# A six-layer block on one core: the first mixture of experts sent in two halves of eight token tiles, before the ranks are counted

**Trace summary.** How to read it: one execution, slowest core, us unless ns; L and a number is a source line. 1 busy time by engine, 2 the same in 40 slices (tenths; PEclk the granted TensorE clock), 3 DMA queues, 4 the chain that set the end, 5 groups by cost and what they waited for, 6 DMA issues and landing times.

```text
span 650.5 us, 13502 instructions
## 1 busy us (share of the span) xinstructions
PE 517.7 (80%) x4921; PEld 394.3 (61%) x4925; DVE 344.1 (53%) x1109; ACT 244.5 (38%) x522; POOL 196.4 (30%) x293
## 2 busy tenths in 40 slices
PE   3786999558884899688888999899958577799960
PEld 1455777445472899544756666666634476699960
DVE  3744388642750233274536666757673265566672
ACT  4746354353010665555523343334314123233310
POOL 5411022330045000651103333323227440407513
PEclk9997799758565999897999999999976587799985
DMA  8994000000002961110500111011102331134322
GB/s 288 267 323 133 1 2 1 2 1 1 0 26 75 99 74 35 50 29 2 196 2 2 11 26 17 3 18 18 18 9 41 102 73 33 46 110 128 100 73 78
DMA packets 117743, 40.87 MB, mean 63 GB/s; under 512 B 76880, under 2 KB 115152, under 8 KB 116944
## 3 DMA queue, kind: packets, MB, share of 16 engines
q1 hardware_dynamic: 114464, 33.52, 22.0%
q0 software_dynamic: 3072, 6.30, 3.4%
q10 hardware_dynamic: 144, 0.19, 0.1%
HBM read 23.68 MB, written 16.32 MB: 61 GB/s over the span
## 4 chain that ended last, share of the span: by engine, by line
PE 62%; DVE 15%; ACT 6%; issue 6%; POOL 6%; DMA 4%; SPq 0%; POOLq 0%; DVEq 0%; ACTq 0%
PE bank L1517 8%; PE bank L1533 4%; PE bank L1378 4%; PE bank L1161 3%; PE bank L1335 3%; PE bank L1283 3%; PE bank L1272 3%; PE bank L1440 3%; PE bank L1426 3%; PE bank L1320 3%; DVE first_max_of L1979 2%; PE bank L1361 2%; PE bank L1234 2%; POOL slot_rows L707 2%; PE bank L1177 2%
## 5 line engine op out<-in xcount | busy, mean ns | idle before, releaser
L973 ACT ACTIVATE score_room<-bank 128x1152 f32<-128x1152 f32 (+1 forms) x43 | 48.3, 1124 | 103.4 <-PE bank L1429 103.4
L740 POOL TENSOR_SCALAR_AFFINE_SELECT score_room<-score_room 128x256 f32<-128x256 f32 x128 | 48.0, 407 | 123.2 <-ACT score_room L973 123.1
L1517 PE MATMUL bank<-sel_room 128*128 128x128 f32 x424 | 62.2, 293 | 1.5 <-issue 1.5
L1517 PEld LDWEIGHTS bank<-sel_room 128*128 128x128 f32 x424 | 55.8, 205 | 3.9 <-issue 1.7
L1966 DVE TENSOR_REDUCE first_max_of<-bank 128x3 f32<-128x384 f32 (+1 forms) x43 | 23.9, 556 | 51.6 <-PE bank L1381 51.6
L762 POOL DMA_INDIRECT w_room<-part_outputs,f_rows x32 | 31.2, 975 | 41.4 <-DMA part_outputs<-sel_room 32.6
L754 POOL DMA_INDIRECT part_rows<-XN,f_rows x32 | 31.4, 983 | 40.5 <-DVE f_rows L1929 32.3
L1533 PE MATMUL bank<-ctxT,h_room 128*128 x212 | 36.3, 297 | 8.7 <-DVE h_room L2033 8.5
L1017 ACT ACTIVATE h_room<-bank 128x256 f32<-128x256 f32 x53 | 20.4, 384 | 56.6 <-PE bank L1517 56.5
L1979 DVE TENSOR_REDUCE first_max_of<-bank 128x3 f32<-128x768 f32 (+1 forms) x43 | 40.6, 944 | 0.0
L1533 PEld LDWEIGHTS bank<-ctxT,h_room 128*128 128x128 f32 x212 | 30.3, 206 | 10.7 <-issue 10.1
(11 more groups left out here) (303 smaller groups left out, 1193.6 us busy)
## 6 DMA issues: line engine op xcount, KB each, us to landing
w_room<-in_w SPq DMA_DIRECT2D x2, 2048.0 KB, 11.5
part_outputs<-sel_room SPq DMA_DIRECT2D x11, 256.0 KB, 2.3
scan_room<-in_w SPq DMA_DIRECT2D x1, 2048.0 KB, 8.7
part_rows<-OV SPq DMA_DIRECT2D x2, 960.0 KB, 9.4
w_room<-part_rows SPq DMA_DIRECT2D x6, 256.0 KB, 4.3
slot_rows<-OV SPq DMA_DIRECT2D x1, 1472.0 KB, 16.2
part_rows<-OV SPq DMA_DIRECT2D x1, 1472.0 KB, 7.5
score_room<-slot_rows SPq DMA_DIRECT2D x5, 256.0 KB, 4.3
```

The source lines that it names most:

```text
L740: last = pool.affine_select(cells, cells, [[0, 2], [1, P]], ALU.is_ge, 0.0, base=0, channel_multiplier=-1)
L973: act.activation(pT[:, v % RING, 0:n, :], banks(3, n)[:, :, 0:CUT], ACT.Exp, scale=-float(AD) ** -0.5).then_inc(e_p, 1)
L1517: last = pe.matmul(ps[n % 2][:, k * P:(k + 1) * P], w12_now[:, n % 2, k * P:(k + 1) * P], turned, start=True, stop=True)
```

**Old kernel.**

- median of 3 runs: 652.21 us (650.21 to 664.25)
- profiled execution: 652.19 us, span 650.5 us
- PE busy: 517.7 us (80%)
- DVE busy: 344.1 us (53%)
- ACT busy: 244.5 us (38%)
- POOL busy: 196.4 us (30%)
- PE granted clock, 40 slices of 16.3 us, tenths: 9997799758565999897999999999976587799985
- PE busy, 40 slices, tenths: 3786999558884899688888999899958577799960

**Computes.**

```python
x = x + _L0_attn_ref(_layernorm(x), ...)      # gated scan
x = x + _L0_xattn_ref(_layernorm(x), ctx, ctx, ...)   # decay attention, 4 heads of 32
x = x + _L0_ffn_ref(_layernorm(x), waff, W1, b1, W2, b2, threshold)   # the first mixture
x = x + _L1_attn_ref(...)                     # gated scan
x = x + _L1_xattn_ref(...)                    # causal attention, 16 heads of 8
x = x + _L1_ffn_ref(...)                      # top-2 mixture

def _L0_ffn_ref(inputs, waff, W1, b1, W2, b2, affinity_threshold):
    aff = (inputs . waff) / (|inputs| |waff| + 1e-09)
    cap = clip(floor(S * sigmoid(aff.mean() - affinity_threshold)), 4, S)
    tcr = one_hot(argmax(softmax(aff)), E)              # one expert per token
    ranks = argsort(argsort(-aff, axis=1), axis=1)      # in its sequence, per expert
    masks = moveaxis(tcr * (ranks < cap), -1, 0)
    def body(acc, expert):
        W1e, b1e, W2e, b2e, me = expert
        h = gelu((inputs * me[..., None]) @ W1e + b1e)
        return acc + (h @ W2e + b2e)
    return sum of body over the 8 experts      # a token that an expert does not take still adds gelu(b1e) @ W2e + b2e
```

**Patch.** The tokens of the first mixture are sent in two parts of eight tiles with 15 slots each (30 slots instead of 23), all of them by their largest affinity, so that no rank is needed for the sending. The ranks are counted inside the loop over the slots, one tile per slot in the first 16, and only choose the row that is gathered back: the token's own, or one shared row that holds the output of a row of zeros. The shares of the other experts are added in each slot by one more product with 8 rows. `gelu(b1) @ W2` is computed ahead of the decay attention. Chunks 1 and 2 are normed within that attention. The scores of the decay attention use copies of the keys that are zero outside the head's 32 features, written by GpSimd, and so 128 rows instead of 32.

```diff
-C_SLOTS = T + E - 1
-C_GROUPS = -(-C_SLOTS // CT)
-C_ZERO = C_SLOTS * P
+C_PARTS = (range(0, T // 2), range(T // 2, T))
+C_TILES = T // 2
+C_PART_SLOTS = C_TILES + E - 1
+C_PART_GROUPS = -(-C_PART_SLOTS // CT)
+C_SLOTS = len(C_PARTS) * C_PART_SLOTS
+C_GROUPS = len(C_PARTS) * C_PART_GROUPS
+C_ZERO = C_PART_SLOTS * P
...
+        head_keys = [QM[:]] + [scan_room[:, i, :].rearrange("p (h s) -> p h s", h=NH) for i in range(5)]
...
-        EARLY = 1
+        EARLY = 2
...
+            for h in range(len(C_PARTS)):
+                sp.dma_start(xg_d[h].rearrange("(t p) d -> p t d", p=P), zero_row.unsqueeze(1).to_broadcast([P, C_PART_SLOTS, P])).then_inc(c_zero, 16)
...
-            sp.wait_ge(c_sent, 16 * (T - 2))
-            sp.wait_ge(c_last_sent, 16 * 2)
             for g in range(C_GROUPS):
-                t0, t1 = group_rows(g)
-                sp.dma_start(xg[:, t0:t1, :], xg_d[t0 * P:t1 * P].rearrange("(t p) d -> p t d", p=P)).then_inc(slot_load[g], 16)
+                if g % C_PART_GROUPS == 0:
+                    sp.wait_ge(c_sent[g // C_PART_GROUPS], 16 * C_TILES)
+                if g == C_GROUPS - 1:
+                    sp.wait_ge(c_xt, 1)
+                sp.dma_start(c_rows_of(g), c_dram(xg_d, g)).then_inc(slot_load[g], 16)
+                if g == C_PART_GROUPS - 1:
+                    sp.wait_ge(c_zout, 1)
+                    for h in range(len(C_PARTS)):
+                        sp.dma_start(y_d[h][C_ZERO:C_ZERO + 1], zero_out[0:1, :]).then_inc(c_zrow, 16)
...
+            def spread_keys(b):
+
+                if b >= len(head_keys):
+                    pool.wait_ge(b_sc, NH * (b - len(head_keys) + 1))
+                for h in range(NH):
+                    last = pool.tensor_scalar(head_keys[b % len(head_keys)][:, h, :], ctxT[:, b * S:(b + 1) * S], col("head")[:, h:h + 1],
+                                              None, ALU.mult)
+                last.then_inc(b_keys, 1)
...
             for b in range(B):
+                if b + KEYS_AHEAD < B:
+                    spread_keys(b + KEYS_AHEAD)
                 if chunk_behind(b + 1) is not None:
                     rstd_of(chunk_behind(b + 1))
+                if b == B - 1:
+                    rstd_of(EARLY)
                 pool.wait_ge(pow_asked, b + 1)
                 pool.tensor_tensor(hv[:], hv2[:], power[:, 0:1].to_broadcast([P, 2 * NH]), ALU.pow).then_inc(pow_done, 1)
-            for c in range(EARLY, C):
-                rstd_of(c)
-            pool.wait_ge(c_sq, T)
-            pool.tensor_tensor(xnm[:], xsq[:], power[:, 1:2].to_broadcast([P, T]), ALU.pow).then_inc(pow_done, 1)
-
-            pool.wait_ge(c_zero, 32)
-            pool.wait_ge(c_rows, 1)
-            for t in range(T):
-                pool.indirect_dma_start(out=xg_d, out_offset=bass.IndirectOffsetOnAxis(ap=to_row[:, t:t + 1], axis=0),
-                                        in_=XN[:, t, :], in_offset=None).then_inc(c_sent if t < T - 2 else c_last_sent, 16)
...
+            for part in C_PARTS:
+                at = slice(part.start, part.stop)
+                pool.wait_ge(c_sq, part.stop)
+                pool.tensor_tensor(xnm[:, at], xsq[:, at], power[:, 1:2].to_broadcast([P, C_TILES]), ALU.pow).then_inc(pow_done, 1)
+
+            pool.wait_ge(c_zero, 16 * len(C_PARTS))
+            for h, part in enumerate(C_PARTS):
+                pool.wait_ge(c_rows, h + 1)
+                for t in part:
+                    pool.indirect_dma_start(out=xg_d[h], out_offset=bass.IndirectOffsetOnAxis(ap=to_row[:, t:t + 1], axis=0),
+                                            in_=XN[:, t, :], in_offset=None).then_inc(c_sent[h], 16)
...
+            def slots_are_stored(h):
+                for g in range(h * C_PART_GROUPS, (h + 1) * C_PART_GROUPS):
+                    pool.wait_ge(slot_stored[g], 16)
+                pool.wait_ge(c_from, h + 1)
...
+            pool.wait_ge(c_zrow, 16 * len(C_PARTS))
+            slots_are_stored(0)
+            for c in range(2):
+                fetch_tokens(c, range(CT))
+            slots_are_stored(1)
+            for c in range(2):
+                fetch_tokens(c + 2, range(CT - 1))
+                rstd_of(c)
+                fetch_tokens(c + 2, range(CT - 1, CT))
...
+            for e in range(E):
+                last = act.activation(gz[:, e, :, e], small[:, COLS["b1"][0] + FK * e:COLS["b1"][0] + FK * e + FK], ACT.Gelu)
+            last.then_inc(c_gb, 1)
...
+            def copy_routes(c):
+                act.wait_ge(c_turn, c + 1)
+                act.activation(affT[:, c * CW:(c + 1) * CW], ps[6][0:E, :], ACT.Copy)
+                act.activation(ohT[:, c * CW:(c + 1) * CW], ps[7][0:E, :], ACT.Copy).then_inc(c_turned, 1)
+
+            for c in range(C - 1):
                 next_layer(c)
-
-            act.wait_ge(pool_const, 1)
-            for e in range(E):
-                last = act.activation(gz[:, e, :, e], small[:, COLS["b1"][0] + FK * e:COLS["b1"][0] + FK * e + FK], ACT.Gelu)
-            last.then_inc(c_gb, 1)
-
-            for c in range(C):
-                act.wait_ge(c_turn, c + 1)
-                act.activation(affT[:, c * CW:(c + 1) * CW], ps[2 + 2 * (c % 2)][0:E, :], ACT.Copy)
-                act.activation(ohT[:, c * CW:(c + 1) * CW], ps[3 + 2 * (c % 2)][0:E, :], ACT.Copy).then_inc(c_turned, 1)
+            copy_routes(0)
+            next_layer(C - 1)
+            for c in range(1, C):
...
+            pe.wait_ge(a_add, C)
+            pe.wait_ge(c_gb, 1)
+            pe.wait_ge(s_w2, 16)
+            for e in range(E):
+                for k in range(FK):
+                    last = pe.matmul(A_OUT[0:E, 0:D], gz[:, e, k, :], w2[:, e, k, :], start=(e == 0 and k == 0),
+                                     stop=(e == E - 1 and k == FK - 1))
+            last.then_inc(c_g0, 1)
...
-                pe.matmul(sk[:, 0:S], ctxT[row, i0:i0 + P], xt[row, i0:i0 + S], start=True, stop=True)
-                pe.matmul(sk[:, S:CUT], ctxT[row, i0 + P:i0 + S], xt[row, i0 + P:i0 + S], start=True, stop=True).then_inc(b_sc, 1)
+                pe.matmul(sk[:, 0:S], keys[:, 0:P], xt[:, i0:i0 + S], start=True, stop=True)
+                pe.matmul(sk[:, S:CUT], keys[:, P:S], xt[:, i0 + P:i0 + S], start=True, stop=True).then_inc(b_sc, 1)
...
+            def affinities(h):
+                for t in C_PARTS[h]:
+                    if t % CT == 0:
+                        pe.wait_ge(xnt_ready, 2 * C + t // CT + 1)
+                    at = (t - C_PARTS[h].start) * E
+                    last = pe.matmul(ps[2 + h][:, at:at + E], xt[:, t * P:(t + 1) * P], col("waffT"), start=True, stop=True)
+                last.then_inc(c_num, 1)
+
+            def totals(h):
+                pe.wait_ge(c_oh, h + 1)
+                width = C_TILES * E
+                sent = oh[:, C_PARTS[h].start:C_PARTS[h].stop, :].rearrange("p t e -> p (t e)")
+                pe.matmul(ps[4 + h][:, 0:width], cst("earlier"), sent, start=True, stop=True)
+                pe.matmul(ps[4 + h][:, width:2 * width], ones[:], sent, start=True, stop=True).then_inc(c_totals, 1)
+
+            def turn_routes(c):
+                if c >= 1:
+                    pe.wait_ge(c_turned, c)
+                for src, bank in ((aff, 6), (oh, 7)):
                     for i in range(CT):
                         last = pe.transpose(ps[bank][0:E, i * P:(i + 1) * P], src[:, c * CT + i, :], ident)
                 last.then_inc(c_turn, 1)
 
-            for t in range(T):
+            pe.wait_ge(b_dec, R)
+            pe.wait_ge(b_ct, R)
+            turn_xn(0)
+            turn_xn(1)
+            affinities(0)
+            turn_xn(2)
+            totals(0)
+            pe.wait_ge(b_num, 2 * B - 1)
+            turn_routes(0)
+            turn_xn(3)
+            affinities(1)
+            turn_routes(1)
+            totals(1)
+            pe.wait_ge(c_sum, 1)
+            pe.matmul(ps[2][:, 0:1], ones[:], asum[:], start=True, stop=True).then_inc(c_mean, 1)
+            pe.wait_ge(c_others, 1)
+            pe.matmul(ps[3][0:1, 0:D], ones[0:E, 0:1], every_zero[:], start=True, stop=True).then_inc(c_zsum, 1)
+            turn_routes(2)
+            turn_routes(3)
+            keep_busy(ps[0], 10)
...
+            def ranks(t):
+                pe.wait_ge(c_turned, t // CT + 1)
                 if t == 0:
-                    pe.wait_ge(c_turned, C)
+                    pe.wait_ge(c_expert, 2)
                 if t >= 2:
                     pe.wait_ge(c_cnt, t - 1)
                 q0 = (t // 2) * S
                 pe.matmul(ps[4 + t % 2][:, 0:S], ohT[:, t * P:(t + 1) * P], affT[:, q0:q0 + S], start=True, stop=True).then_inc(c_row, 1)
...
-                    last = pe.matmul(ps[6 + g % 2][:, i * P:(i + 1) * P], hS[:, n % 2, k, :], w2[:, bass.ds(e, 1), k, :],
-                                     start=(k == 0), stop=(k == FK - 1))
-                last.then_inc(c_y, 1)
-
-            pe.wait_ge(c_badd, C)
```

(150 more changed lines are left out.)

143 lines of the change are left out of this document (48 added, 95 removed).

**Estimate beforehand.** Where the change acts, a serial stretch and not an engine was taken to bound the kernel; -50 ahead of the slots, +25 in them, -5 behind gave -30, so 622 us, range 607 to 640.

**Outcome.** Run time went down by 2.4%.

| | before | after |
|---|---|---|
| median | 658.14 us (650.21 to 664.25, 4 runs) | 634.53 us (634.04 to 635.04, 4 runs) |
| profiled execution, span | 652.19, 650.5 us | 635.02, 633.1 us |
| ratio | | 0.9755, 95% interval 0.9722 to 0.9789 |
| PE / DVE / ACT / POOL busy | 517.7 / 344.1 / 244.5 / 196.4 us | 516.3 / 352.9 / 250.9 / 228.5 us |

The change makes the kernel 2.45% faster, some 16 us of the 650 at which both were compared (the runs of before spread far more than those of after, and the ratio leaves the disturbed ones out; so the medians of the first line are further apart).

The account below looks back on a forecast made before the run.

Parts of the forecast that it names:

- The work ahead of the slots: From the last chunk's norm to the first slot: product, rank counting and half the sends leave; 50 us earlier.
- The slots: Slot loop: added slots and products take 2.6 us for 16 slots, 2.2 for 14; 25 us lost.
- Behind the slots: After the last slot: first chunk starts sooner, 5 us; a higher clock and closer chunks, a further 2 us.
- The decay attention: In the decay attention: norms and key copies cost about 2 us.
- The strongest way to the slower side: PE, ACT, DVE wait by turns in slot loop, 3.4 us per slot; key copies delay attention; 655 us; slower 0.04.

**Why the prediction was right in its direction and wrong in its size.**

The forecast was 622 us, 30 us faster. Measured are 634.5 us, ratio 0.9755: 16 us faster, inside the range of 607 to 640 but about half of the gain. In the two traces it is 17.4 us. The main cause is the time of the slots: they lost 42.3 us, where the forecast had 25.

- **The work ahead of the slots.** The forecast said that the counting of the ranks, the product of gelu(b1) with W2 and half of the sends leave the path, put the first send at 144 us and the first slot at 162 instead of 212, a gain of 50. Measured: 145.76 and 160.45 us, a gain of 51.6. Right. Inside this number lie two effects in the decay attention, below, that the forecast did not have.
- **The slots: the step that failed.** The forecast priced the products added to a slot by their columns, 0.15 us for the other experts' share and twice that for the rank: 2.6 us for a slot with a rank product, 2.2 for one without, 72 us in all. Measured: 3.21 and 2.40 us, 89.2 us in all. What it put at nothing is the loading of the weights. The two added products have operands of 8 rows among products of 128, and PE neither loads their weights nor the next ones ahead of time. In the trace each costs 0.39 us more than over 128 rows, and 46 of them (16 ranks, 30 shares) come to 17.9 us, against a miss of 17.3. With the same products made over 128 rows, zeros below the 8, a slot with both fell from 3.21 to 2.44 us and one without a rank from 2.40 to 2.01, the 30 slots took 73.9 us, near the 72 of the forecast, and the kernel 622.9 us. With the rank counting left out of DVE, the slots took 89.4 us, no less. The forecast also had DVE count for 1.04 us per tile; that is the pace of the counting stretch in the kernel before. DVE's two operations took some 0.4 us each in the kernel after, and did not matter. And it took the 0.14 us of a record for the low clock, where the granted clock of that stretch was 0.79; over 128 rows a share product took 0.22 us and a rank product 0.44, not 0.15 and 0.30.
- **Behind the slots.** The forecast gave 5 us for the first chunk's earlier start and 2 for a higher clock and closer chunks. Measured: the first chunk begins 10.1 us behind the last slot instead of 15.4, and the fourth 24.4 us behind the first instead of 26.6. Right.
- **The decay attention: two terms missed that nearly cancel.** The forecast had only 2 us of cost here. The masked keys (copies with zeros outside the head's 32 features, so that the scores go over 128 rows) are worth half of the whole result or more: alone in the kernel before they gave 642.2 us (ratio 0.9854), and without them the kernel after took 642.9. The scores took 48.9 us with them instead of 57.8, and 7.7 of these 8.9 us lie in the first seven steps, where the granted clock was 0.52 without them (65 to 75 us of the kernel before) and 1.00 with them. Against this stands the product of gelu(b1) ahead of the attention: it delays the scores by 6 us, and to take it away from behind the attention had brought only 3.4, since other work ran beside it there and the clock was lower without it (0.61 against 0.89 in 145 to 160 us). Put ahead of the attention in the kernel with masked keys alone, it made it 2 us slower. The early norms are the last part: from the first score to the attention's last addition to X it took 64.8 us in the kernel after and 61.0 with the masked keys alone.
- **The sending in two parts by itself** was not built alone. What remains between 0.9900 (masked keys and early product in the kernel before) and 0.9755 is about 9 us, and holds the early norms too. By these two traces it begins the slots some 45 us earlier, and the added slots and the 8-row products nearly ate that.

So of the forecast's 30 us one loss was 17 us too small, and the gains together were some 5 us too small, which leaves the 17.4 of the traces. The strongest way to the slower side was a slot of 3.4 us through engines that wait for one another. The size of the slot came near to it, the mechanism not: PE was busy without a gap.

With both products over 128 rows and their zeros written early, the gelu(b1) product in a wait of PE's, and the second part's square norms behind the first send, the kernel took 615.2 us, ratio 0.9461 (0.9407 to 0.9516): twice the gain of the change. The products over 128 rows are the part of it that is shown from the slot to the end of the kernel. The move of the gelu(b1) product into the wait gave 626.2 us from 634.5 and ended the slots 6.4 us earlier, but most of its gain at the end came in where the two kernels are the same; with both products over 128 rows and another order of work behind the slots, the same move ended them 5.6 us earlier and left 622.9 us against 622.5.

**What to carry to other kernels.**

A product with few rows between products of 128 rows is priced by the weight loads that it uncovers, and not by its columns alone: where zeros can be written outside the critical stretch, give it all 128 rows (here 0.39 us per product at the upper clock, (3.21 - 2.44) / 2). Before moving work off a chain, look for the branch that ran beside it, and at the clock with and without it: 12 us taken from the chain bought 3.4. Where PE waits for a small chain of DVE and GpSimd work is the place for a product that nobody needs yet: here it ended the slots some 6 us earlier, twice. And a gain in the middle of a kernel is to be read at the end of the stretch that was changed as well: the same instructions behind it took from 341 to 352 us here, more than most of these edits were worth.

**What the hardware showed that was not expected.**

- A product with operands of 8 rows among products of 128 cost 0.39 us more than the same product over 128 rows (slots of 3.21 and 2.44 us), half before it and half behind it.
- With score products of 32 rows, PE busy for 10.00 of 10.00 us, the granted clock was 0.52; with the same scores over 128 rows, PE busy for 10.00 of 10.00, it was 1.00 (65 to 75 us of before, and of before with masked keys). The Trainium skill (TensorE: Matmul & The Clock Gate, "Why this matters for your kernels") asks only for continuous work to keep the clock up; here continuous work was not enough for a time. Few rows do not hold the clock down for good: in 75 to 105 us of before it was 1.00 with the same 32-row products.
- A DVE operation of 0.20 us on 64 columns took 4.14 us beside three GpSimd memsets (0.95, 1.80 and 1.80 us), and 0.65 us beside the first one alone.
